# Count stage of a graph network: two of every 16 steps' key one-hots made by GpSimd instead of VectorE

**Trace summary.** The page is one execution under the profiler, slowest core; times in us unless marked ns, Lnnn a source line. Parts: engine busy times, 40 slices in busy tenths (PEclk is TensorE's granted clock), DMA queues, the critical chain, the costliest instruction groups (busy, mean ns, idle before and its releaser), DMA issues. The chain is left out here.

```text
span 2246.4 us, 35285 instructions
## 1 busy us (share of the span) xinstructions
PE 1822.5 (81%) x10692; PEld 1279.5 (57%) x10692; DVE 1328.5 (59%) x3113; ACT 1067.3 (48%) x2345; POOL 847.4 (38%) x891
## 2 busy tenths in 40 slices
PE   6777799979999973778778878778888778888776
PEld 2666665557888741345555555545555555555554
DVE  6999877664333363855555555555555555555585
ACT  1789867545423450234434444434444434444465
POOL 2000000010000016766666666666666666666500
PEclk8555599999999996889898999898989998999987
DMA  3100000005300012323333223323233233233311
GB/s 96 32 2 2 2 8 1 5 25 151 91 1 6 1 44 76 84 76 81 78 80 84 77 80 82 78 78 83 77 82 81 77 81 83 77 82 82 80 35 29
DMA packets 132194, 133.01 MB, mean 59 GB/s; under 512 B 28887, under 2 KB 102062, under 8 KB 132014
## 3 DMA queue, kind: packets, MB, share of 16 engines
q1 hardware_dynamic: 104238, 73.55, 11.2%
q0 software_dynamic: 27776, 57.20, 10.4%
HBM read 125.84 MB, written 4.82 MB: 58 GB/s over the span
## 5 line engine op out<-in xcount | busy, mean ns | idle before, releaser
L2275 POOL DMA_INDIRECT rows<-x_l,src x856 | 821.2, 959 | 478.2 <-issue 224.4
L2400 ACT ACTIVATE bent<-psum 128x512 f32<-128x512 f32 x214 | 127.6, 597 | 595.9 <-DMA near<-e_ends 315.8
L2361 PE MATMUL psum<-both,node_hot 128*128 128x144 f32 x1712 | 307.1, 323 | 60.1 <-issue 48.4
L2361 PEld LDWEIGHTS psum<-both,node_hot 128*128 128x128 f32 x1712 | 266.0, 214 | 132.6 <-issue 115.2
L2548 DVE TENSOR_TENSOR acc<-acc,psum 128x144 f32 x428 | 127.1, 297 | 286.6 <-remote 225.0
L2293 PEld LDWEIGHTS psum<-hot,x_r_parts 128*128 x1284 | 134.0, 104 | 245.3 <-issue 224.2
L2415 ACT ACTIVATE apart<-iota,rel 128x128 bf16<-128x128 f32 x856 | 270.5, 388 | 2.5 <-PE psum L2361 2.5
L2293 PE MATMUL psum<-hot,x_r_parts 128*128 128x256 bf16 x1284 | 201.4, 295 | 84.5 <-DVE hot L2454 49.2
L2313 PE MATMUL psum<-bent,att_heads 128*128 128x512 f32 x428 | 246.3, 665 | 9.1 <-issue 5.0
L2296 PE MATMUL psum<-edges,w_e 128*128 128x512 f32 x428 | 236.8, 637 | 0.9 <-issue 0.8
L2458 DVE TENSOR_TENSOR bent<-psum,bent 128x512 f32<-128x512 f32 x214 | 147.0, 687 | 133.1 <-issue 104.5
(11 more groups left out here) (347 smaller groups left out, 2403.7 us busy)
## 6 DMA issues: line engine op xcount, KB each, us to landing
rel_row<-e_rel_rows SPq DMA_DIRECT2D x107, 256.0 KB
edges<-edge_t SPq DMA_DIRECT2D x428, 32.0 KB
rows<-x_l,src POOLq DMA_INDIRECT x856
edge_part<-edge_t SPq DMA_DIRECT2D x40, 320.0 KB, 3.1
new<-e_new_before SPq DMA_DIRECT2D x26, 64.0 KB
new<-e_new_behind SPq DMA_DIRECT2D x26, 64.0 KB
ht<-x SPq DMA_DIRECT2D x6, 256.0 KB, 2.8
x_l<-rows SPq DMA_DIRECT2D x4, 320.0 KB
```

What stands on the lines that cost most here:

```text
L2275: e.indirect_dma_start(rows[:, g % ring, j * ROW:(j + 1) * ROW], None, k.xl, bass.IndirectOffsetOnAxis(ap=src[:, at:at + 1], axis=0)).then ...
L2361: final = e.matmul(to, near_hot[:, at, j, :], both[:, at, j, :], start=j % 2 == 0, stop=j % 2 == 1)
```

**Timings so far.**

- median of 3 runs: 2247.79 us (2246.18 to 2250.17)
- the profiled execution, its own time: 2248.18 us
- its span: 2246.4 us
- PE busy in the span: 1822.5 us (81%)
- DVE busy in the span: 1328.5 us (59%)
- ACT busy in the span: 1067.3 us (48%)
- POOL busy in the span: 847.4 us (38%)
- matmuls of the count stage (L874), first and last start: 57.9 and 277.9 us
- DVE busy from 57 to 120 us: 63.00 of 63.00 us
- DVE busy from 165 to 228 us: 58.63 of 63.00 us
- PE busy from 165 to 228 us, granted clock: 48.61 of 63.00 us, 0.50
- POOL busy from 57 to 278 us: 0.00 us

**Task.**

```python
edge_index = jnp.stack([src, dst])
h = jnp.maximum(_layernorm(x, axis=-1), 0.0)
x = x + _L0_gnn_ref(h, edge_index, ...)   # segment_sum of gated messages, GRU, batch norm
h = jnp.maximum(_layernorm(x, axis=-1), 0.0)
x = x + _L1_gnn_ref(h, edge_index)
h = jnp.maximum(_layernorm(x, axis=-1), 0.0)
x = x + _L2_gnn_ref(h, src, dst, ...)     # segment_sum(feat[src], dst) / degree, two matmuls
h = jnp.maximum(_layernorm(x, axis=-1), 0.0)
x = x + _L3_gnn_ref(h, edge_index, edge_attr_32, ...)  # attention and feed-forward
```

**Patch.** For each chunk of 16 steps, VectorE's comparison for the keys covers the first 14 steps (7 pairs). The keys' one-hots of the other two steps are made by GpSimd, with one comparison of 128x125 against a per-partition scalar each. GpSimd waits for the same room in the ring as VectorE does, and TensorE waits for GpSimd's operations too before the first matmul of a chunk. The last, shorter chunk is VectorE's alone.

```diff
+        pool_hots, by_vector = k.flag("hots_by_gpsimd"), 7
+
+        def pairs_of(q):
+            return min(keep, s.csteps + s.csteps % 2 - q * keep) // 2
...
                     for to, table, of in ((lows, c.lows, c.low), (keys, c.keys, c.key)):
-                        wide_of = to.shape[3]
+                        wide_of, pairs = to.shape[3], few // 2
+                        if to is keys:
+                            pairs = min(pairs, by_vector)
                         of_step = of[:, lo:lo + few].rearrange("p (n o i) -> p n o i", o=1, i=2)
                         every = table[:, :, :].rearrange("p (o v) i -> p o v i", o=1)
                         e.tensor_tensor(
-                            to[:, q % ring, 0:few // 2, :, :], every.to_broadcast([P, few // 2, wide_of, 2]),
-                            of_step.to_broadcast([P, few // 2, wide_of, 2]), ALU.is_equal).then_inc(*hots.up())
+                            to[:, q % ring, 0:pairs, :, :], every.to_broadcast([P, pairs, wide_of, 2]),
+                            of_step[:, 0:pairs, :, :].to_broadcast([P, pairs, wide_of, 2]), ALU.is_equal).then_inc(*hots.up())
...
+            @block.gpsimd
+            def _(e):
+                for q in range(chunks):
+                    if pairs_of(q) > by_vector and q >= ring:
+                        e.wait_ge(counted.sem, counted.at(min(s.strides, (q - ring + 1) * per)))
+                    for i in range(2 * by_vector, 2 * pairs_of(q)):
+                        at = q * keep + i
+                        e.tensor_scalar(keys[:, q % ring, i // 2, :, i % 2], c.keys[:, :, i % 2], c.key[:, at:at + 1], None,
+                                        ALU.is_equal).then_inc(*pool_hots.up())
...
                     if j % per == 0:
                         e.wait_ge(hots.sem, hots.at(2 * (j // per) + 2))
+                        e.wait_ge(pool_hots.sem, pool_hots.at(sum(max(0, 2 * (pairs_of(q) - by_vector)) for q in range(j // per + 1))))
```

**Effect.** Slower: a run takes 1.7% more time than it did.

The changed kernel took 2285.92 us (median of 8, 2283.93 to 2288.50) against 2248.63 us (median of 8) for the kernel before, timed beside it: a ratio of 1.0167, with a 95% interval of 1.0156 to 1.0178, so some 37 us slower. The profiled execution took 2285.61 us with a span of 2283.8 us, 37.4 us over the span before.

What follows compares the result with a forecast made beforehand. TensorE's cadence, 2.46 us per chunk, was taken to bound the count stage; with GpSimd's operations excluding VectorE's, VectorE would need 2.7 us, 0.25 us more, some 22 us over 89 chunks. Forecast 2267 us, range 2246 to 2290 us.

Steps and rivals of the forecast that it cites:

- What bounds the stage: Count stage: TensorE's own cadence, 2.46 us per chunk of two strides, ends last; VectorE, at 2.42 us, doesn't set the end.
- What the relief of VectorE is worth: Count stage: VectorE sheds 0.15 us per chunk, 13 us over 89 chunks; at most 2 to 3 us reach the end.
- Who is held: Count stage: VectorE's two-SBUF-input operations and GpSimd's exclude each other, so VectorE needs 2.7 us per chunk, some 22 us more.
- a row of layer 0: Profile row cited as price: VectorE's 128x4 operation took 0.82 us during GpSimd's additions, 0.16 us once GpSimd was done.
- The other way out: Rival: GpSimd holds VectorE only briefly, TensorE's cadence stands, time stays 2247 us; chance of within 0.2% 0.25.
- the sum: VectorE per chunk: 2.42 - 0.15 + 2 x 0.3 = 2.87 us, less about 0.15 for overlap: 2.7 us.
- What a GpSimd operation takes: Count stage: one GpSimd operation of 128x125 takes 0.25 to 0.4 us, estimated from a 128x640 cast of 0.72 us.

**Why the prediction had the direction right and the size and the mechanism wrong.**

The count stage is taken here from the start of its first matmul to the start of its last: 220.0 us before, 257.4 us with the change. Times relative to the kernel before are ratios of medians on the same chip.

- **What bounds the stage: right.** The prediction said that TensorE's own sequence, with a pause at every third stride, sets the pace of 2.46 us per chunk, and VectorE does not. When VectorE, in the changed kernel, made no one-hots after the third chunk, the stage still took 230.9 us. One more wait on TensorE, on a semaphore long satisfied, stretched it to 228.7 us with the kernel otherwise as before. ScalarE's copies were not full either: from 228 to 278 us of the kernel before, ScalarE was busy for 41.26 of 50 us.
- **What the relief of VectorE is worth: right.** An eighth of the keys off VectorE was to give next to nothing. With GpSimd filling zeros, never late, and VectorE making 14 steps, the kernel took 1.0034 of the time before; with VectorE making all 16 and only the extra wait added, 1.0036. The relief shows in neither, with intervals of about 0.1% either way.
- **Who is held: wrong.** This is the step that failed. The prediction had VectorE wait for GpSimd, and a chunk of 2.7 us as VectorE's two operations plus 0.3 us for each of GpSimd's. In the count stage it is GpSimd that is held, by VectorE's operations of over 1 us with two SBUF inputs: 0.63 us alone, 2.2 to 2.6 us behind a pair of them. VectorE's two operations took 1.25 and 1.07 us on average, 2.32 us per chunk, and VectorE waited 51.3 us for TensorE instead of 8.5. The prediction had its price from a row of layer 0, where a VectorE operation of 128x4 with two SBUF inputs took 0.82 instead of 0.16 us. That was another pairing: there GpSimd's operations of 1.26 us filled its queue and VectorE's was the short one.
- **The other way out: half of it came true.** The prediction's rival had GpSimd hold VectorE only briefly, and the time stay. A lows' comparison of VectorE was indeed lengthened by no more than 0.13 us (1.35 instead of 1.22 us), and the time rose all the same: neither the sum nor the rival had GpSimd come too late for TensorE.
- **What a GpSimd operation takes: too small.** An estimate of 0.25 to 0.4 us from a cast stood against 0.63 us free and 1.5 us on average.
- **The added wait: left out.** TensorE's extra wait per chunk costs 8.7 us (0.36%) although it holds nothing up. In a stage that TensorE's own sequence paces, it had to be in the sum.

So the rise came as forecast, but not for the reason given: the forecast rise of about 19 us was to come from a VectorE with no time left, and the measured 37 us came while VectorE had time to spare. That part of the agreement is luck.

**The main cause.** GpSimd's two operations of a chunk came too late for TensorE, because VectorE's comparisons held their reads of SBUF. One operation got through per pair of VectorE's operations and, on average, one more while VectorE stood idle, 2.25 + 0.63 = 2.88 us per chunk, against TensorE's 2.46. From 165 to 228 us GpSimd was busy for 63.00 of 63.00 us, and the stage took 257.4 instead of 220.0 us.

Of these 37.4 us, 8.7 are the price of the added wait, by the run with the wait alone; the other 28.7, by subtraction, are GpSimd's lateness. TensorE's rows show 24.2 of them: 10.8 us in 29 waits for GpSimd, and 13.4 us because the pauses before its clears are longer than with the added wait alone (69.9 against 56.5 us). Each wait for GpSimd is followed by a pause of 1.5 to 1.6 us, where the others take 0.8 to 1.0 us. Why a wait lengthens the pause behind it was not tested.

Nearly all of the 28.7 us went away when GpSimd read nothing (zeros in place of the comparison, 240 ns each, 1.0034), and when it read once instead of twice (a constant in place of the scalar, 1.0032): then an operation was held through one VectorE operation, 0.9 to 1.7 us, and was in time but for one. They went away as well when VectorE's one-hots were left out (GpSimd at 0.63 us, the stage at 230.9 us) and, all but 3.7 us, when GpSimd had one operation per chunk instead of two (1.0055), though each was held as long as ever. With two operations in every second chunk the kernel took 1.0121: GpSimd had time to spare, but the two in a row, 4.87 us, came at the edge of the two chunks that the ring gives them. There the stage took 26.7 us more than before, 18 without the added wait: TensorE's waits for GpSimd make up 8.9 us, and its pauses are 7.2 us longer than with the added wait alone (63.7 against 56.5); the rest was not settled.

That an operation's two reads are the scalar and the table, each held once, is the reading that fits the constant, the pair and a rare operation that began just before one of VectorE's, met that one only and took 1.67 us. The trace shows operations, not reads, and three operations in other runs, of 6.3 to 7.75 us, were held longer than this reading says.

The Trainium skill, page "SBUF — State Buffer", section "Who interferes with whom", says that a VectorE instruction with two SBUF inputs contends with a GpSimd instruction that reads SBUF, and not with one that only writes there. This trace agrees: comparisons up to 2.6 us, zeros at 0.24 us. The same section of the Trainium skill calls what the two share an exclusive lock and says that "Issue order, not op shape, decides who blocks." For VectorE's operations that is what is seen here. The other way round it is not, in this stage: a VectorE comparison that began inside a GpSimd operation of 0.63 us, with up to 0.55 us of it to go, was at most 0.13 us longer, and here the measurement decides.

**What to carry to other kernels.**

Work given to an engine with nothing to do isn't free when a busy engine's operations hold up its reads, as VectorE's two-input comparisons held GpSimd's here: cost it by the busy engine's operations that it must wait out (here up to two, one with the scalar's read gone), and ask by when its result is needed. Give it work that writes and doesn't read, or reads once, or little enough that a late end reaches nobody. And before handing an engine's work away, see that this engine is what ends last: here it was TensorE's sequence, which gained nothing and paid 8.7 us for one more wait per chunk.

**What the runs showed of the hardware that was not expected.**

- A wait on TensorE for a semaphore that had long reached its value cost about 0.1 us in this stage (8.7 us for 90).
- GpSimd's comparisons were held by VectorE's for up to two whole operations (2.2 to 2.6 us instead of 0.63), while VectorE's comparisons of 1.22 us were lengthened by at most 0.13 us.
- A GpSimd comparison of 128x125 in f16 took 0.63 us with a per-partition scalar, 0.56 us with a constant, and a fill of the same size 0.24 us.
- In the runs with a constant in place of the scalar, with GpSimd at work in every second chunk only, and with one GpSimd operation per chunk, a single GpSimd operation, near 131 to 134 us, soon after VectorE's 25 small reductions, took 7.50, 7.75 and 6.30 us, through six or seven VectorE operations, and TensorE waited for it for up to 3.9 us. Why it was held so much longer than the rest stays open; the changed kernel itself has none of these.
